# When the eight pieces of w1 are fetched in an attention plus feed-forward kernel on eight cores

## The diff under test

Eight pieces of `w1` are issued by GpSimd's queue, each under a wait. Before, three wait for the landing of `x2T` of group 0 and stand in the program ahead of `out_proj(12)`, and five wait for the landing of `uT` of tile 14 and stand ahead of `out_proj(13)`. After, all eight stand at the first place; pieces 0 and 1 wait for the landing of `pT` of tile 14, pieces 2 to 7 for that of `pT` of tile 15. The wait for the last tile's scores in `load_w1` stays.

```diff
     copy_u(e - 2)
     transpose_u(e - 2)
     transpose_p(e)
-    for n in range(3):
-        load_w1(n, t_x2T[0])
+    for n in range(8):
+        load_w1(n, t_pT[e - 1 if n < 2 else e])
     out_proj(e - 3)
     finish_a(e - 3)
     finish_b(e - 3)
     context(e - 1)
     copy_u(e - 1)
     transpose_u(e - 1)
-    for n in range(3, 8):
-        load_w1(n, t_uT[e - 1])
     out_proj(e - 2)
```

## The program it belongs to

```python
x = x + _layernorm(attn(_layernorm(x)))      # q, k, v from W_qkv; softmax over 4096 keys; W_out
x = x + _layernorm(ffn(_layernorm(x)))
# ffn: expert_out = gelu(xt @ w1 + b1) @ w2 + b2, w1 is 1024 x 4096, w2 is 4096 x 1024
#      out = expert_out * sum of the two normalised top router probabilities
```

## The kernel as it stood

| what | value |
|---|---|
| time, median of 3 runs | 1100.13 us (1099.73 to 1102.63) |
| profiled execution, its own time | 1101.89 us |
| its span on the slowest core (core 3) | 1100.4 us |
| spans of the eight cores | 1090.8 to 1100.4 us |
| TensorE busy | 1068.2 us (97% of the span) |
| mean granted clock of each core | 0.996 to 0.998 |
| TensorE's share of the chain that ended last | 94% |
| `w1b` pieces, issue to landing, median | 24.0 us |
| `w2b` pieces, issue to landing, median | 61.9 us |

### Its profile

One profiled execution on the slowest core, in us unless ns is written; L12 is line 12 of the kernel. 1 busy time (PEld: TensorE's weight loads), 2 busy tenths in 40 slices (PEclk: granted clock), 3 DMA queues, 4 the chain that ended last, 5 costly groups with the idle time before them and its releaser, 6 DMA issues.

```text
span 1100.4 us, 14076 instructions; the slowest of 8 cores (1090.8 to 1100.4 us)
## 1 busy us (share of the span) xinstructions
PE 1068.2 (97%) x5192; PEld 492.3 (45%) x5192; DVE 345.1 (31%) x713; ACT 316.7 (29%) x514; POOL 96.8 (9%) x171
## 2 busy tenths in 40 slices
PE   5999999999999999999999999889999999999996
PEld 2554444444444444444444444334444444444444
DVE  0663742333443333333433032023003300330033
ACT  0564432222333232222332223102430233013300
POOL 7320000000000000000001230001000000000000
PEclk9999999999999999999999999999999999999998
DMA  9999983543334444443359999993201220120012
GB/s 123 166 183 209 165 183 58 106 105 88 81 74 94 87 105 105 106 100 87 79 88 107 147 161 196 167 200 118 45 1 66 69 57 1 58 77 20 1 41 75
DMA packets 152867, 110.03 MB, mean 100 GB/s; under 512 B 117600, under 2 KB 128096, under 8 KB 152800
## 3 DMA queue, kind: packets, MB, share of 16 engines
q0 software_dynamic: 31120, 62.94, 29.3%
q1 hardware_dynamic: 121680, 46.20, 22.5%
HBM read 88.69 MB, written 25.17 MB: 103 GB/s over the span
## 4 chain that ended last, share of the span: by engine, by line
PE 94%; DMA 3%; POOL 1%; another core or an unknown queue 1%; issue 0%; DVE 0%; ACT 0%; POOLq 0%; DVEq 0%; SPq 0%; ACTq 0%
PE pAll L116 93%; DMA wkb<-wk 2%; DMA uT<-ub 2%; PE pAll L120 1%; POOL wkb L110 1%; POOL wqb L110 0%; DVE yt L886 0%; ACT ub L588 0%; POOLq L985 0%; DVE st L856 0%; DVE yt L853 0%; DVEq L985 0%; DVE mv L862 0%; POOL xn L110 0%
## 5 line engine op out<-in xcount | busy, mean ns | idle before, releaser
L116 PE MATMUL pAll<-xnT,qt 128*128 128x512 bf16 x1024 | 225.3, 379 | 0.0
L116 PE MATMUL pAll<-xn,pT 128*128 128x512 bf16 x1024 | 223.6, 379 | 0.0
L116 PE MATMUL pAll<-x2T,w1b 128*128 128x512 bf16 x1024 | 222.6, 379 | 0.0
L116 PEld LDWEIGHTS pAll<-xn,pT 128*128 128x128 bf16 x1024 | 100.1, 98 | 121.0 <-issue 0.4
L116 PEld LDWEIGHTS pAll<-xnT,qt 128*128 128x128 bf16 x1024 | 100.1, 98 | 120.9 <-issue 0.3
L116 PEld LDWEIGHTS pAll<-x2T,w1b 128*128 128x128 bf16 x1024 | 99.7, 98 | 120.0 <-issue 1.1
L528 DVE TENSOR_REDUCE nmx<-pAll 128x1 f32<-128x1024 f32 x64 | 78.1, 1222 | 180.0 <-PE pAll L116 180.0
L116 PE MATMUL pAll<-w2b,h1b 128*128 128x512 bf16 (+1 forms) x528 | 115.5, 376 | 8.5 <-DMA w2b<-w 8.5
L534 ACT ACTIVATE pb<-pAll,nmx 128x1024 bf16<-128x1024 f32 x64 | 71.3, 1114 | 168.8 <-DVE nmx L528 168.8
L116 PE MATMUL pAll<-w2b,h1a 128*128 128x512 bf16 (+1 forms) x528 | 113.3, 373 | 0.0
L116 PEld LDWEIGHTS pAll<-w2b,h1b 128*128 128x128 bf16 x528 | 51.8, 99 | 69.6 <-issue 12.6
(11 more groups left out here) (86 smaller groups left out, 595.4 us busy)
## 6 DMA issues: line engine op xcount, KB each, us to landing
xf<-xo POOLq DMA_DIRECT2D x16, 512.0 KB, 5.4
x2s<-xf POOLq DMA_DIRECT2D x16, 512.0 KB, 3.2
w1b<-w POOLq DMA_DIRECT2D x8, 1024.0 KB, 24.0
w2b<-w POOLq DMA_DIRECT2D x8, 1024.0 KB, 61.9
x2r<-x2s POOLq DMA_DIRECT2D x16, 512.0 KB, 4.5
y<-yt SPq DMA_DIRECT2D x15, 512.0 KB, 2.7
xn<-xo POOLq DMA_DIRECT2D x16, 256.0 KB, 29.2
xn<-xr POOLq DMA_DIRECT2D x16, 256.0 KB, 56.8
```

Source lines behind the costliest of these rows:

```text
L116: e.matmul(o, l, m, start=f, stop=s), after, sig)
```

## Expected

TensorE was taken as the limit almost everywhere, standing still only for transfers where the change acts. Gains of 1.9 and 7.5 us less 6 us lost gave 3 us faster, 1097 us; predicted 1097.5 us, range 1092 to 1106.

## Measured

Change in run time: -0.26%.

Over 20 runs each, the changed kernel took 0.9974 of the time of the kernel before, with a 95% interval of 0.9962 to 0.9986: 2.9 us less, with 1.3 us either way. The medians of all runs are 1101.15 and 1102.38 us; the ratio leaves out the runs in which the cores of one die or of both ran at a lower clock, nine of the 20 after the change. Timed once more on another occasion it took 0.9962 (0.9949 to 0.9976). The profiled execution took 1098.99 us, with a span of 1097.5 us on its slowest core, core 5; the eight cores took 1090.4 to 1097.5 us.

A forecast was written before the change was run, and what follows sets the result against it.

The forecast's parts named there:

- its 8.5 us of waits: Second layer of group 0: four waits for w2b, 8.5 us together, about 1 us left; 7.5 us gained.
- The wait of tile 13's projection: Projection of tile 13: its 1.9 us wait for its uT was counted as gained.
- two pieces go out early: w1 pieces 0 and 1 go out at about 578, tile 15's transposed probabilities land at 612 instead of 624.
- 7 us a piece: w1 and w2b stream: 7 us for each piece, so pieces 2 to 7 end near 657.
- the store of tile 12 would stand behind all pieces: GpSimd's list: the store lands near 659, tile 14's power moves to about 666, tile 15's projection stalls about 6 us.
- The 6 us: Projection of tile 15: standing still for about 6 us, counted as lost.
- left 1 us of waits: Second layer of group 0: w2b lands by about 720 under a later layer, about 1 us of waits remains.
- strongest way to be wrong: Tile 15's transpose stays near 624, list opens at 671, stall 18 us, time 1109 us; slower had chance 0.31 overall.

## Review

### Why the prediction was right

The change made the kernel 2.9 us faster; 3 us faster was forecast. The main cause is that the last piece of `w2b` landed 7 us sooner (719.2 in place of 726.6), and that a new stall of 6.7 us put the layer that reads it off, so that its 8.5 us of waits are gone. With the stall taken away 5.0 us of them came back, so the sooner landing by itself is worth the smaller part. The forecast named both. But 2.9 us are 0.26%, inside the 0.3% within which it would call the times equal, and to that outcome it had given only 0.27; the interval reaches over the line.

**The cause, in one sum.** On the slowest cores of the two profiles (cores 3 and 5) TensorE reaches the first layer of group 1 2.9 us sooner, and what follows takes 342.6 us in both. The waits for `w2b` went: 8.5 us, 1.7 us of lowered clock, and 0.7 us that the four breaks in the stream of matmuls cost by themselves. The wait of tile 13's projection went (2.1 us with its break). One wait of 6.7 us before tile 15's projection came, with 0.2 us of break and 2.0 us of clock. The core had also started this part 1.3 us later (context of tile 13 at 579.50 in place of 578.23); the eight cores start it between 577.8 and 580.3 us before and 578.4 and 580.1 after, and up to there the two programs are the same, so this is the spread of the cores and no work of the change. -10.9 - 2.1 + 8.9 + 1.3 is -2.8 us. Of these terms the one for tile 13's projection is luck of the core: no other core of the profile before had that wait.

**What makes `w2b` land sooner.** The forecast said: two pieces go out early, so the transpose of tile 15's probabilities is short, so the rest goes out sooner. That is what happened. The transpose took 8.11 us in place of 26.84, the rest went out at 607.9 in place of 627.0 (612 was forecast; the first two went out at 581.5, not 578), and the last `w2b` landed at 719.2 in place of 726.6 (720 was forecast). The runs show that both halves are needed. With two pieces early and the other six under the old wait for the transposed context the ratio to the kernel before was 1.0010 (0.9997 to 1.0023), with the new wait of the last five pieces alone 0.9989 (0.9975 to 1.0003), with both, and the stores of tile 12 left ahead of the last six pieces, 0.9936 (0.9917 to 0.9956). On the slowest cores the stream ends at the opening of the wait plus 7.7 to 8.0 us a piece. The forecast spoke of 7 us a piece, which its own figures do not give: thirteen pieces from 628 to 726 are 7.5 us each, and its 612 to 720 for fourteen are 7.7. It was 8.0, which is 3 us more over the stream, and an opening 4 us sooner than forecast made up for that: two misses that cancel. Whether the transpose was short because two pieces stood ahead of it and not three, or because they had gone out 16 us ahead and not 7, no run separates.

**What the list costs.** The forecast said that the store of tile 12 would stand behind all pieces, land near 659, hold the load of tile 15 and with it the power of tile 14, and stop the projection of tile 15 for about 6 us. It landed at 660.5, the power ran at 667.59 (666 was forecast) and the wait was 6.7 us. GpSimd took its list in order: the power's input was ready at 643.8, and it ran only behind the load of 661.10 and the eight issues from 661.68 on, while VectorE waited 24.53 us for it. The Trainium skill states this order on its page "Perfetto Trace Analysis", section "Tensor Engine Instruction (MATMUL, LD_WEIGHTS)"; the 24.53 us agree. With the stores of tile 12 put ahead of the last six pieces and nothing else changed, the wait was gone and the kernel took 1095.92 us, ratio 0.9936. Against the 0.9974 of the change the longer list costs 4.2 us of the 7.0 that the waits alone would bring; against the 0.9962 of its second timing it costs 2.9 us, and the two intervals overlap. That the list made the stall is shown; its price is only known to lie near 3 to 4 us.

**What was off, if not in the sum.** The 6 us was taken as a plain cost. It is one only in part. Without it, 5.0 us of waits on `w2b` and 1.6 us of clock came back on the slowest core. And with the new wait of the last five pieces alone, the longer list added a stall of 9.4 us and took away 6.0 us of waits on `w2b`: the ratio went from 0.9989 to 1.0004 only, and these intervals overlap. The forecast did see that the layer "starts later" and left 1 us of waits, so the sum came out. The clock was not in it: 1.7 us lost before and 2.0 us after, which happened to cancel. Nor were the cores: the forecast was worked out on the slowest one, and the average core gained only 1.2 us.

**The other side.** The forecast's strongest way to be wrong was that the transpose of tile 15's probabilities would still end near 624, which would make the stall 18 us and the time 1109 us. It did not come about in any of the profiles with two pieces ahead of the transpose, which took 5.4 to 10.6 us there. It priced this case too high: where the transpose was left beside three pieces and the list made long, the transpose ended at 616, the stall was 9.4 us and the kernel 1.0004 of the time before, not slower by 9 us.

**Left open.** Whether issuing `w2b` near 661 in place of 626 costs anything at all is not settled by a run of its own: the one made for it, with tile 14's power on ScalarE, brought a stall of its own (TensorE waited 3.89 us for ScalarE). The ends of the two streams (means of 717.4 and 716.3 us) put it at about 1 us, an estimate: the means of eight cores in one profile of each kernel, with the issues near 661 and near 626.

### What to carry to other kernels

Where a queue of large transfers stays full from the opening of a wait on, as here, its end is that moment plus a nearly fixed time a piece (7.3 to 8.3 us in these runs): count the pieces on either side of a wait before expecting anything of moving the wait, and do not count on issuing the last ones sooner. Before putting bulk loads ahead of a small store in one list, follow who waits for that store to land; here it was a load, and behind that load a power on 128 numbers that held a PSUM bank. A new stall ahead of an old one costs only the difference: to price it, ask what the engine would have waited for otherwise. And a change worked out on the slowest core has to be looked for on the others too: here the slowest gained about three times what the average core did.

### What the runs showed of the hardware that was not expected

The transposing DMA of 1 MB (128 by 4096 values of two bytes) took 5.4 to 10.6 us on all cores when two pieces of `w1` had gone out 15 to 16 us ahead of it, and 16.4 to 26.8 us when three had gone out 7 to 9 us ahead. A stream of pieces that read 2 MB each from memory and write 1 MB as bf16 ran at 7.7 to 8.0 us a piece on the slowest core of six kernels, whatever was moved around it, small stores included, and at 7.3 to 8.0 us over all their cores. And TensorE lost 1.3 to 2.9 us of clock after single waits of 2.1 to 9.4 us, but not after every wait of that size. On the slowest core of the kernel before a wait of 2.07 us was followed by sixteen matmuls in 5.30 us. With two pieces early alone, core 4 waited 3.52 us and the sixteen matmuls behind it took 3.61 us.
